# Adaptive FFN with a spilled intermediate: spill slots apart from the x ring, 16 spilled tiles instead of 22, weights laid out ahead by the host

### What is the reference?

```python
# x (128, 64, 1024) f32, cond (128,) int, cond_w (16, 64, 64), ffn_w (1024, 1024), ffn_b (1024,)
W = cond_w[cond]
y = einsum('bct,bcd->bdt', x, W)
input_scale  = max(max|y| / 448, 1e-12)            # one scale for the whole of y
y_q = round(clip(y / input_scale, -448, 448))
weight_scale = max(max|ffn_w| / 448, 1e-12)
w_q = round(clip(ffn_w / weight_scale, -448, 448))
out = x + einsum('bsi,oi->bso', y_q, w_q) * (input_scale * weight_scale) + ffn_b
```

### What does the change do?

Spilled y now leave from 5 slots of their own (used in turn), so the x ring is written by loads of x alone, and a load of x waits only for the product that read the slot before. With 49 slots of 512 KB in all, 16 tiles are spilled instead of 22. The FFN weight comes transposed from the host, so the transposes and copies are gone, and the clip writes `w_qt` directly. The bias is loaded with a broadcasting DMA instead of a load of one row, a TensorE broadcast and a copy. `cond_w` comes as one 128x1024 block, loaded by one DMA, and lies in the 49th slot. Two more x tiles are loaded again in stage 2 (62 instead of 60), and VectorE's order of the work in its loop differs.

```diff
-SLOTS = 44
+SLOTS = 48
+TRANSIT = 5
...
-    IN_RING = range(LAST, LAST + 4)
-    spilled = [p for p in range(LAST) if (p % 4 == 2 if p < 24 else p % 2 == 0)]
-    kept = [p for p in range(PAIRS - 2) if p not in spilled and p not in IN_RING]
+    spilled = [p for p in range(48) if p % 3 == 2]
+    kept = [p for p in range(LAST) if p not in spilled]
...
     def y_slot(p):
 
+        if p in spilled:
+            return SLOTS - TRANSIT + spilled.index(p) % TRANSIT
         return RING + kept.index(p) if p in kept else p % RING
...
     def x_slot2(n):
 
-        return order[n] % RING if n < 4 else y_slot2(n - 2)
+        if n < 2:
+            return order[n] % RING
+        return SLOTS if n == 2 else y_slot2(n - 1)
...
-    def w_turn_at(c):
-
-        return 37 + c + c // 3
+    def w_clip_at(c):
+
+        return 34 + c + c // 3
...
-            load_x(0)
-            load_x(1)
-            load_x(2)
-            sp.dma_start(bias_row, ffn_b.rearrange("(a o) -> a o", a=1)).then_inc(s_biasrow, 16)
-            for p in range(3, RING):
+                sp.dma_start(y_dram[j * P:(j + 1) * P, :], slots[:, y_slot(p), :]).then_inc(s_spill[j % TRANSIT], 16)
+
+            for p in range(RING):
                 load_x(p)
-
-            for p in range(LAST + LAG):
-                if p < LAST and p not in spilled:
-                    sp.wait_ge(s_y, RING + p + 1)
-                    load_x(p + RING)
+            for p in range(LAST):
+                sp.wait_ge(s_y, RING + p + 1)
+                load_x(p + RING)
                 if p - 1 in spilled:
                     spill(p - 1)
-                if p - LAG in spilled:
-                    sp.wait_ge(s_yred, 2 + p - LAG + 1)
-                    sp.wait_ge(s_spill[(p - LAG) % RING], 16 * spills_in(p - LAG))
-                    load_x(p - LAG + RING)
-                if p % 3 == 0 and p // 3 < OC:
+                if p % 3 == 0 and p // 3 < TC:
                     c = p // 3
-                    sp.dma_start(w_raw(c), ffn_w[c * P:(c + 1) * P, :]).then_inc(s_wload[c], 16)
+                    sp.dma_start(w_raw(c), ffn_wt[c * P:(c + 1) * P, :]).then_inc(s_wload[c], 16)
+                if p == 3 * TC:
+                    sp.dma_start(bias[:, :], ffn_b.rearrange("(a o) -> a o", a=1).broadcast_to([P, O])
+                                 ).then_inc(s_bias, 16)
 
             def load_again(n):
-                sp.wait_ge(s_round, n - 1)
+                if n == 2:
+                    sp.wait_ge(s_sel, PAIRS)
+                else:
+                    sp.wait_ge(s_round, n)
...
+            load_again(2)
             for n in range(PAIRS - 1):
-                if 4 <= n + 4 < PAIRS:
-                    load_again(n + 4)
+                if n + 3 < PAIRS:
+                    load_again(n + 3)
                 store(n)
...
-            pe.wait_ge(s_ones, 1)
-            pe.wait_ge(s_biasrow, 16)
-            for n in range(HALVES):
-                last = pe.matmul(ps_o[:, 0, n * BANK:(n + 1) * BANK], ones, bias_row[:, n * BANK:(n + 1) * BANK],
-                                 start=True, stop=True)
-            last.then_inc(s_bcast, 1)
-
...
-                for c in range(OC):
-                    if w_turn_at(c) == p:
-                        turn_w(c)
                 y_of(p)
...
-            for h in range(2):
-                act.dma_start(w_all[h * C:(h + 1) * C, :, :], cond_w.rearrange("k c d -> c k d")
-                              ).then_inc(s_wcond, 16)
+            act.dma_start(slots[:, SLOTS, :], cond_w).then_inc(s_wcond, 16)
             act.sem_inc(s_ycopy, 2)
-            act.sem_inc(s_wqt, 2)
-            act.wait_ge(s_bcast, 1)
-            act.activation(bias[:, :], ps_o[:, 0, :], ACT.Copy).then_inc(s_bias, 1)
...
+            for p in range(PAIRS - 2):
+                slot = y_slot(p)
+                before = [q for q in spilled if q < p and y_slot(q) == slot]
+                if before:
+                    act.wait_ge(s_spill[spilled.index(before[-1]) % TRANSIT], 16 * len(before))
+                    act.wait_ge(s_yred, 2 + before[-1] + 1)
+                if W_AT <= slot < W_AT + TC:
+                    act.wait_ge(s_wint, 1 + slot - W_AT + 1)
                 act.wait_ge(s_y, RING + p + 1)
-                act.activation(slots[:, y_slot(p), :], ps_y[:, p % 2, :], ACT.Copy).then_inc(s_ycopy, 1)
-
-            def copy_w(c):
...
+                        dve.tensor_scalar(w_qt[:, c, :], w_int(c), -Q_MAX, Q_MAX, ALU.max, ALU.min
+                                          ).then_inc(s_wclip, 1)
...
             clip(0)
+            dve.wait_ge(s_bias, 16)
             add_bias(0)
+            clip(1)
             for n in range(PAIRS - 1):
-                clip(n + 1)
+                finish(n)
+                if n + 2 < PAIRS:
+                    clip(n + 2)
                 add_bias(n + 1)
-                finish(n)
...
+    by_c = np.asarray(L0_cond_weights).transpose(1, 0, 2).reshape(L0_cond_weights.shape[1], -1)
+    inputs = {"x": x, "cond": itok_B_0_15, "cond_w": np.concatenate([by_c, by_c]),
+              "ffn_wt": np.asarray(L0_ffn_weight).T, "ffn_b": L0_ffn_bias}
```

More of the change, by code:

```diff
@@ L18, with adaln_ffn_kernel @@
 SELS = 4
-SLOTS = 44
+SLOTS = 48
+TRANSIT = 5
 LAG = 3
-def adaln_ffn_kernel(nc: bass.Bass, x, cond, cond_w, ffn_w, ffn_b, out):
+def adaln_ffn_kernel(nc: bass.Bass, x, cond, cond_w, ffn_wt, ffn_b, out):
     B, C, T = x.shape
-    NCOND, _, D = cond_w.shape
-    O, _ = ffn_w.shape
+    D = C
+    NCOND = cond_w.shape[1] // D
+    _, O = ffn_wt.shape
     PAIRS = B * C // P
     TC = T // P
-    OC = O // P
     HALVES = O // BANK
@@ L34, in adaln_ffn_kernel @@
     GROUPS = PAIRS // SELS
-    assert 2 * C == P and D == C and T == 2 * BANK and O == HALVES * BANK and OC == 8 and PAIRS == 64
+    assert 2 * C == P and NCOND * D == T and T == 2 * BANK and O == HALVES * BANK and TC == 8 and PAIRS == 64
     x_rows = x.rearrange("b c t -> (b c) t")
@@ L50, in y_slot @@
     def y_slot(p):
+        if p in spilled:
+            return SLOTS - TRANSIT + spilled.index(p) % TRANSIT
         return RING + kept.index(p) if p in kept else p % RING
-    order = [62, 63, 60, 61, 56, 57, 58, 59] + [p for p in kept if p < LAST] + spilled
+    order = [62, 63, 60, 61, 56, 57, 58, 59] + kept + spilled
     FIRST_BACK = PAIRS - N_SPILL
@@ L62, in x_slot2 @@
     def x_slot2(n):
-        return order[n] % RING if n < 4 else y_slot2(n - 2)
+        if n < 2:
+            return order[n] % RING
+        return SLOTS if n == 2 else y_slot2(n - 1)
     def y_slot2(n):
         return x_slot2(after_store(n - FIRST_BACK)) if n >= FIRST_BACK else y_slot(order[n])
-    W_AT = SLOTS - OC - 1
+    W_AT = SLOTS - TRANSIT - TC
     W_SCALE_AT = 30
-    def w_turn_at(c):
-        return 37 + c + c // 3
+    def w_clip_at(c):
+        return 34 + c + c // 3
     with ExitStack() as ctx:
@@ L82, in sem @@
             return ctx.enter_context(nc.semaphore(name))
-        slots = sb("slots", [P, SLOTS, T], F32)
+        slots = sb("slots", [P, SLOTS + 1, T], F32)
         w_qt = sb("w_qt", [P, TC, O], F16)
         bias = sb("bias", [P, O], F32)
-        w_all = sb("w_all", [P, NCOND, D], F32)
         w_sel = sb("w_sel", [P, SELS, P], F32)
@@ L90, in adaln_ffn_kernel @@
         cond_in = sb("cond_in", [1, B], I32)
-        w_max = sb("w_max", [P, OC], F32)
+        w_max = sb("w_max", [P, TC], F32)
         y_max = sb("y_max", [P, PAIRS], F32)
@@ L96, in adaln_ffn_kernel @@
         y_dram = nc.dram_tensor("y_dram", [N_SPILL * P, T], F32)
+        w_all = slots[:, SLOTS, :].rearrange("p (k d) -> p k d", k=NCOND)
         consts = x_q[:, :, :].rearrange("p b t -> p (b t)").bitcast(F32)
         ident = consts[:, 0:P]
-        ident16 = consts[:, P:P + P // 2].bitcast(F16)
         ones = consts[0:1, 2 * P:3 * P]
-        bias_row = slots[0:1, W_AT - 1, :]
-        cond_raw = slots[0:1, W_AT - 2, 0:B].bitcast(I32)
+        cond_raw = consts[0:1, 3 * P:3 * P + B].bitcast(I32)
         def w_raw(c):
-            return slots[:, W_AT + 1 + c, :]
+            return slots[:, W_AT + c, :]
         def w_int(c):
-            return slots[:, W_AT + c, 0:T // 2].bitcast(I16)
-        def w_q(c):
-            return slots[:, W_AT + c, 0:T // 2].bitcast(F16)
+            return w_qt[:, c, :].bitcast(I16)
         ps_y = ctx.enter_context(nc.psum_tensor("ps_y", [P, 2, T], F32))
@@ L118, in adaln_ffn_kernel @@
         scal_all = ps_o[:, 0, BANK:BANK + 4]
-        s_biasrow = sem("bias_row_loaded")
         s_cond = sem("cond_ready")
         s_wcond = sem("cond_w_loaded")
-        s_wload = [sem(f"w_loaded{c}") for c in range(OC)]
+        s_wload = [sem(f"w_loaded{c}") for c in range(TC)]
         s_xload = [sem(f"x_loaded{r}") for r in range(RING)]
-        s_spill = [sem(f"y_spilled{r}") for r in range(RING)]
+        s_spill = [sem(f"y_spilled{r}") for r in range(TRANSIT)]
         s_xback = [sem(f"x_loaded_again{r}") for r in range(RING)]
@@ L132, in adaln_ffn_kernel @@
```

(95 more changed lines are left out.)

### What does the profiler show before the change?

How to read it: one execution, slowest core, us unless ns; L and a number is a source line. 1 busy time by engine, 2 the same in 40 slices (tenths; PEclk the granted TensorE clock), 3 DMA queues, 4 the chain that set the end, 5 groups by cost and what they waited for, 6 DMA issues and landing times.

```text
span 393.6 us, 5707 instructions
## 1 busy us (share of the span) xinstructions
PE 353.4 (90%) x2122; PEld 224.4 (57%) x2122; DVE 269.6 (69%) x286; ACT 146.4 (37%) x136; POOL 41.3 (10%) x147
## 2 busy tenths in 40 slices
PE   1299878879799897599999999999999999999996
PEld 0099778868799897444444444444444444444442
DVE  0037775747566564667787777788777788888885
ACT  1135444434577544222333333233333233333320
POOL 1022211115542221000000000000000000000000
PEclk9999999999999999889999999999999999999999
DMA  7649999899999996019999999999999999999994
GB/s 262 218 160 338 329 353 411 307 356 361 329 334 343 380 363 234 2 47 304 364 346 401 343 363 358 366 361 360 382 353 385 357 345 386 335 391 359 368 329 181
DMA packets 36806, 126.61 MB, mean 322 GB/s; under 512 B 5938, under 2 KB 5939, under 8 KB 36788
## 3 DMA queue, kind: packets, MB, share of 16 engines
q1 hardware_dynamic: 34706, 125.85, 88.3%
q10 hardware_dynamic: 2082, 0.52, 0.6%
HBM read 81.27 MB, written 45.09 MB: 321 GB/s over the span
## 4 chain that ended last, share of the span: by engine, by line
PE 73%; DMA 21%; issue 2%; DVE 1%; SPq 1%; ACT 1%; DVEq 0%
PE ps_o L327 57%; PE ps_y L307 15%; DMA y_dram<-slots 11%; DMA slots<-in_x 9%; DMA slots<-in_ffn_b 1%; PE ps_o L282 1%; SPq L159 1%; PE ps_o L298 0%; ACT slots L366 0%; DVE y_max L423 0%; ACT x_q L381 0%; PE ps_o L292 0%; DVE slots L465 0%; DVE x_q L452 0%; DVE scal_row L405 0%
## 5 line engine op out<-in xcount | busy, mean ns | idle before, releaser
L327 PE MATMUL ps_o<-w_qt,x_q 128*128 128x512 f16 x1024 | 222.9, 381 | 2.0 <-DVE x_q L452 2.0
L327 PEld LDWEIGHTS ps_o<-w_qt,x_q 128*128 128x128 f16 x1024 | 100.6, 98 | 124.0 <-issue 4.5
L307 PE MATMUL ps_y<-w_sel,slots 128*128 128x128 f32 x1024 | 123.0, 280 | 24.1 <-DMA slots<-in_x 16.2
L307 PEld LDWEIGHTS ps_y<-w_sel,slots 128*128 128x128 f32 x1024 | 118.5, 195 | 28.9 <-DMA slots<-in_x 19.5
L381 ACT ACTIVATE x_q<-slots,scal 128x1024 int16<-128x1024 f32 x62 | 71.2, 1148 | 145.8 <-PE ps_o L327 145.8
L423 DVE TENSOR_REDUCE y_max<-slots 128x1 f32<-128x1024 f32 x62 | 75.2, 1219 | 64.4 <-ACT slots L366 64.2
L465 DVE SCALAR_TENSOR_TENSOR slots<-ps_o,scal,slots 128x1024 f32<-128x1024 f32 (+1 forms) x65 | 82.4, 1268 | 46.8 <-PE ps_o L327 46.8
L366 ACT ACTIVATE slots<-ps_y 128x1024 f32<-128x1024 f32 x62 | 63.5, 1024 | 75.5 <-PE ps_y L307 75.5
L459 DVE TENSOR_TENSOR slots<-slots,bias 128x1024 f32<-128x1024 f32 x64 | 78.0, 1219 | 0.0
L241 POOL COPY w_sel<-w_all 64x64 f32 x128 | 30.4, 237 | 112.3 <-PE ps_y L307 92.2
L452 DVE TENSOR_SCALAR x_q<-x_q 128x1024 f16<-128x1024 int16 x64 | 27.0, 421 | 1.3 <-ACT x_q L381 1.3
(11 more groups left out here) (24 smaller groups left out, 10.2 us busy)
## 6 DMA issues: line engine op xcount, KB each, us to landing
slots<-in_x SPq DMA_DIRECT2D x124, 512.0 KB, 5.8
out<-slots SPq DMA_DIRECT2D x63, 512.0 KB, 6.6
y_dram<-slots SPq DMA_DIRECT2D x22, 512.0 KB, 7.4
slots<-y_dram SPq DMA_DIRECT2D x22, 512.0 KB, 7.3
slots<-in_ffn_w SPq DMA_DIRECT2D x8, 512.0 KB, 6.6
w_all<-in_cond_w ACTq DMA_DIRECT2D x2, 256.0 KB, 14.9
out<-slots SPq DMA_DIRECT2D x2, 256.0 KB, 2.1
slots<-in_cond ACTq DMA_DIRECT2D x1, 0.5 KB
```

What stands on the lines that cost most here:

```text
L307: last = pe.matmul(ps_y[:, p % 2, c * P:(c + 1) * P], slots[:, p % RING, c * P:(c + 1) * P], w_sel[:, p % SELS, :], start=True, stop=True)
L327: return pe.matmul(ps_o[:, buf, half_out], x_q[:, buf, c * P:(c + 1) * P].bitcast(F16), w_qt[:, c, half_out], start=(c == 0), stop=(c == T ...
```

### What were the times without the change?

| what | value |
|---|---|
| median of three runs | 396.05 us (395.44 to 397.85) |
| profiled execution, its own time | 395.39 us |
| span of the profiled execution | 393.6 us |
| PE busy | 353.4 us (90%) |
| DVE busy | 269.6 us (69%) |
| ACT busy | 146.4 us (37%) |
| POOL busy | 41.3 us (10%) |
| DMA | 126.61 MB, mean 322 GB/s |
| chain that ended last | PE 73%, DMA 21%, issue 2% |

### Did it help?

Change in run time: -7.1%.

The changed kernel takes 368.1 us (median of four runs, 366.67 to 370.62) against 396.2 us: a ratio of 0.929, 95% interval 0.923 to 0.936, or 28.1 us less. The profiled execution took 367.11 us, with a span of 365.4 us.

The account below looks back on a forecast made before the run. Stage 1, paced by DMA at 358 GB/s and then TensorE, ends near 141 us; barrier 5.4 us, TensorE-bound stage 2 223 us and tail 3.4 us give a 373 us span, 374 us device time, range 366 to 383 us.

Parts of the forecast that it names:

- mechanism: Ahead of stage 2: conditional weights load sooner, spills leave the chain of waits, transposes go; stage 1 ends near 141 us.
- One term: Stage 1: DMA moves 38.8 MB at 358 GB/s until pair 48, near 111 us; 16 last pairs take 30 us, ending at 141.
- the spill and then the load into the same slot: Stage 1's chain: 8.92 us of spill, then 3.79 us of x load in one slot; waits for x sum to 16.2 us.
- The start: Stage 1: one packed load and no bias broadcast let TensorE begin near 10 us instead of 19.65 us.
- The bias broadcast: Start of stage 1: its removal, with the packed load, should let TensorE begin near 10 us.
- the forecast's other bound: Stage 1: TensorE needs 119 us for 64 pairs, so an end near 130 us if nothing waits.
- The way to a slower kernel: Stage 2: x loaded again comes late, a microsecond on each of 64 tiles, saving cut to 20 us; slower had chance 0.02.
- The price put on it: Late x in stage 2 would give 438 us; held unlikely, with 0.02 for a slower kernel.

### Why was the prediction right, and what it had wrong?

Direction and mechanism held: 374 us was forecast, between 366 and 383 us, and 368.1 us were measured. Some luck is in the number. One term was too long by 8 us (stage 1 was to end at 141 us and ended at 133.0 us), and waits that were not foreseen gave 4.4 us back: with 22 spills, where none of them is left, the kernel took 363.7 us, below the range.

- **Main cause of the 28 us.** Spilled tiles (y written to DRAM until stage 2) no longer leave from the ring of x slots. So SyncE's queue, which issues these loads and stores in order, no longer stands until a spill has landed. With the 16 spills alone put back into the ring, and the wait with them, the changed kernel took 400.0 us instead of 368.1 us: the whole gain was gone. With the 22 spills of the kernel before in both, and all else as in the changed kernel, spilling from the ring took 386.9 us and spilling from slots apart 363.7 us: 23.2 us. In the kernel before the queue had stood for 67.7 us in 22 such waits, and TensorE for 16.2 us for x. How the 23.2 us divide between the standing queue and the later request for the x of the spilled slot was not separated.
- **How it acts.** The forecast named the spill and then the load into the same slot, and in the chain of the kernel before the load behind each such wait is indeed that one. It did not see that the wait holds back the loads of all other slots too. With slots apart, but a wait for each spill added to the queue that nothing needed, the kernel took 382.2 us, 14 us more. That is the queue alone, with no slot shared between spills and x: TensorE waited 7.7 us for x, and 9.0 us because a spill issued late held one of the spill slots, which a late y needed. The Trainium skill says where such a wait sits, in "DMA: Bandwidth & Descriptors", section "Anatomy of one DMA" (of the GpSimd path): a semaphore wait happens on the issuing sequencer before dispatch. The trace agrees, with those 67.7 us on SyncE's queue.
- **The start.** Forecast: near 10 us instead of 19.65 us, by one packed load of the conditional weights. It was 8.92 us; the load took 5.9 us to land where two in 256-byte packets took 14.9 us each. With only that load put back the kernel took 378.0 us, 9.9 us more, and its first product came at 19.51 us. The bias broadcast, which the forecast named beside the load, was still gone then, so it had no part. The same page of the Trainium skill asks, under "Specifications", for at least 512 B a transfer for line rate; the trace agrees as far as 14.9 against 5.9 us go, though the number of loads changed with the size.
- **The sum.** Put together from runs: 396.2 us before; 386.9 us with everything changed but the spills (start, bias and transposes: 9.3 us); 363.7 us with the 22 spills apart as well (23.2 us); 368.1 us with 16 spills (4.4 us back). The ratios of each run to the kernel beside it give 8.6, 25.5 and 6.1 us for the same steps. The start alone saved 10.8 us in the first step (19.65 to 8.87 us). Four of the eight groups of transposes stand in the chain of the kernel before, with 0.45 us each; eight would be 3.6 us, so that some 14 us were to be expected. In the execution of that step that was profiled, the longest of four, 5 us went into longer waits for x (21.2 against 16.2 us) and 3 us into slower products of stage 1 (126.2 against 123.0 us busy).
- **The term that was mis-sized.** The forecast took 358 GB/s, read where the DMA engines' share was 1.00, for their ceiling, and let DMA set the pace up to pair 48 of 64: 38.8 MB in 108 us, and stage 1 to end at 141 us. It ended at 133.0 us. The changed kernel moves 418 GB/s from 80 to 100 us, and with 22 spills, 3.1 MB more, TensorE ran without a stop. So TensorE bounds stage 1, 119.8 us busy from 8.92 to 133.0 us, and the forecast's other bound, TensorE's own work ending near 130 us if nothing waits, was the right one. The margin is small: with 22 spills the DMA engines moved 415 to 418 GB/s from 40 to 120 us. The Trainium skill has, in "DMA: Bandwidth & Descriptors", section "Where 436 GB/s comes from", about 358 GB/s for a core, half of what it gives a memory stack of two cores, as what binds transfers between HBM and SBUF, and 435 GB/s as the ceiling of the SBUF ports. For this kernel on one core the measurement decides against the first: 418 GB/s between DRAM and SBUF, and even in the kernel before 411 GB/s over the 12 us from 60 to 72 us.
- **What was not foreseen.** 16 spills instead of 22 gain nothing: with 22 the kernel is 4.4 us faster. One spill in three pairs beside the load of the weight makes the last blocks of the weight late (14.02 us to landing in the chain), which costs TensorE 2.0 us and then slower products (3.38 us for 16 instead of 1.88 us), and the last y share slots with the spills (1.1 us). With one spill in four pairs there the first wait was absent (22 spills) or 0.5 us (16 spills); but that other spacing of the 16 made the second wait 7.2 us, and the kernel took 370.9 us. Whether some spacing of 16 reaches the 363.7 us was not tried.
- **The way to a slower kernel.** The forecast feared x loaded again too late in stage 2. It did not come: that stage's 1024 products ran in 223.76 us without a break, against 222.96 us. The price put on it, 438 us, was added to the span of the kernel before (393.6 less 20 plus 64 us); as a device time it would have been 440 us.

### What carries over to other kernels?

A wait for a store in an in-order issuing queue is paid by every load behind it. Look at the queue's own waits, and give stores slots of their own so that nothing needs the wait, even if the number of stores stays. A mean DMA rate at a full busy share is not the ceiling: read it in stretches of a few us, and take the highest that lasts. Fewer bytes are worth nothing once another engine sets the pace, and the slots saved elsewhere may bring a wait of their own.

### What did the runs show of the hardware that was not expected?

The DMA engines' busy share does not tell how much they move: 1.03 goes with 422 GB/s, 1.14 with 371 GB/s and 0.82 with 211 GB/s, all in the kernel before within 6 us.

A short wait of TensorE can cost more than itself. In the changed kernel it stood for 2.04 us until 68.42 us. Its busy times by stretch there (us, PE, PEld, DVE, ACT, POOL, granted clock, DMA share, GB/s):

```profile
64.00:66.00 2.00, 2.00 (x21) 2.00 (x20) 0.45 (x2) 1.02 (x1) 0.46 (x2) 1.00 1.03 414
66.00:68.00 2.00, 0.38 (x4) 0.19 (x2) 1.97 (x2) 1.02 (x1) 0.46 (x2) 1.00 1.03 414
68.00:70.00 2.00, 1.58 (x8) 1.57 (x9) 0.84 (x5) 0.00 (x0) 0.00 (x0) 0.62 1.02 416
70.00:72.00 2.00, 2.00 (x11) 1.96 (x10) 0.00 (x0) 0.00 (x0) 0.00 (x0) 0.53 1.03 414
72.00:74.00 2.00, 2.00 (x18) 1.90 (x17) 1.50 (x3) 1.02 (x1) 0.47 (x2) 1.00 1.03 416
```

Behind the wait the granted clock was 0.62 and 0.53, mostly the lower of its levels (1.2 GHz), and 16 products took 3.38 us; with 22 spills from slots apart, where that wait is missing, they took 1.88 us. In the kernel before a wait of 2.87 us until 86.77 us was followed by a granted clock of 1.00, and the same wait of 2.1 us in the changed kernel, once with the conditional weights loaded as before and once with a needless wait added to SyncE's queue, left the clock at 1.00 and the next 16 products at 1.88 us. Why the one and not the others is open.
